# Feed-forward output: low-rank factors multiplied into the weight slices on chip, and output banks signalled one by one

## The chip, the cores and the metric

One Trainium2 chip; the kernel runs on one of its cores. The metric is the device time of one execution in microseconds (us), smaller is better. The engines are TensorE (PE, and PEld for its weight loads), VectorE (DVE), ScalarE (ACT), GpSimd (POOL) and SyncE (SP), which issues the DMAs here.

## What is computed

One layer of a sandwich of a Mamba2-like mixer and a gated feed-forward, on an input of 2 x 512 x 512 floats:

```python
x = x + layernorm(attn(layernorm(x)))       # projections, convolution, chunked scan, gate, projection back
x = x + layernorm(ffn(layernorm(x)))

def lora_linear(x, w, a, b):                # rank 16, scaling 2
    return x @ w.T + ((x @ a.T) @ b.T) * 2.0

def ffn(x):                                 # 512 -> 1376 -> 512
    h1 = lora_linear(x, w1, lora_A1, lora_B1)
    h3 = lora_linear(x, w3, lora_A3, lora_B3)
    return lora_linear(silu(h1) * h3, w2, lora_A2, lora_B2)
```

The change touches the last of these, the output of the feed-forward: g @ w2.T + ((g @ A2.T) @ B2.T) * 2, where g has 1376 channels.

## The kernel before, in words

Every engine has its program, written out in one function each, and they meet only at semaphores. Weights come as slices of 128 x 512 floats. STREAM (L99, made by stream, L81 on) is the one order in which SP loads them into a ring of four buffers, raw; a load of slice n waits until slice n - 4 has had its low part made. A product in full precision is three matmuls of rounded numbers (products3, L1247): high x high, low x high, high x low. So each raw slice is copied by ScalarE to a rounded high part and POOL subtracts this from the slice to give the low part (low, L442 on; high, L569 on). ScalarE and POOL walk through STREAM in its order too, each with a cursor that advance moves up to a given slice; what a slice waits for, everything later on that engine waits for.

The mixer takes the first 1716 us or so and is not touched. The feed-forward has two batches b of 11 tiles o, each of 128 hidden channels by 512 tokens. A tile has four slices: w1, w3, aux (the factors B1, B3 and A2) and w2. Slice A (factors A1 and A3) opens a batch, slice B2 closes it. For each tile:

- up (L1459 on), TensorE: 12 matmuls of w1, one of its low-rank factors (L1465), then the same for w3: 26 matmuls of 512 columns. They write two of three banks of PSUM in turn.
- hidden: ScalarE takes the SiLU of the first bank (L817), VectorE multiplies by the second (L1166), ScalarE copies the high part of the result y (L821), VectorE makes its low part (L1169).
- down (L1468 on), TensorE, one tile late: for each of four blocks of 128 tokens three matmuls of y with w2 into banks 3 to 6, which sum over all tiles, and two matmuls (L1483, L1484) that sum A2 times y's high and low part into bank 7. One signal, f_down, follows.

So TensorE's order is up(0), up(1), down(0), up(2), down(1) and so on. Between up(0,7) with down(0,6) and up(0,8) it turns the tokens of batch 1, 16 transposes into four uses of the three banks (L1389), which ScalarE and VectorE take out (L730, L1048). At the end of batch 0 comes the product of batch 1 with slice A (lora_low(1)), then down(0,10). ScalarE's low_high (L802) and VectorE's low_low (L1157) take its result out.

At the end of a batch ScalarE doubles and rounds bank 7 (L841), VectorE writes its low part (L1203), four matmuls with B2 (L1502) add it to banks 3 to 6, and one signal, f_end, releases VectorE's final: statistics of four blocks (L1031), their aggregates (L1036), POOL's inverse root (L504, L506, in norm_scale), the normalisation of four blocks (L1176), four adds to the residual (L1180), and SP stores each block (L429). In batch 0 down(1,0) waits until all four blocks are normalised.

Beside batch 0, VectorE does the norm and residual of batch 1 after the mixer: statistics after tile 1, residual (normalisation L1041, adds L1123) and statistics after tile 3, normalisation after tile 5. POOL's norm_scale for it stands in POOL's program at tiles 2 and 4, between slices.

ScalarE's order per tile is: w1 and w3 of the next tile, hidden, then aux and w2 of the next tile, which wait for the down of two tiles ago:

```python
                for o in range(OT):
                    if o + 1 < OT:
                        advance(("w3", b, o + 1))
                    hidden(b, o)
                    if o + 1 < OT:
                        advance(("w2", b, o + 1))
```

Of the kernel before, what the change touches and what calls it, by code (L numbers as in the profile page):

```python
# [5 lines left out]
P = 128  # L6
# [74 lines left out]
def stream():  # L81
    every = []
    for t in range(LAST + 1):
        for c in range(NC):
            every += step_slices(t, c)
            if t == 0 and c == 0:
                every.insert(0, ("dt", 0, 0))
    for b in range(BATCH):
        if b == 0:
            every.append(("A", b, 0))  # L90
        for o in range(OT):
            every += [("w1", b, o), ("w3", b, o), ("aux", b, o), ("w2", b, o)]
        if b + 1 < BATCH:
            every.append(("A", b + 1, 0))
        every.append(("B2", b, 0))
    return every
# [8 lines left out]
def build(nc, x_in, w_stream, dt_w, f_stream, params, head_rows, const_f, out):  # L105
# [4 lines left out]
    with ctx:  # L110
# [100 lines left out]
        s_aux = sem("s_aux")  # L211
        f_s2h, f_s2l, f_end = sem("f_s2h"), sem("f_s2l"), sem("f_end")
# [90 lines left out]
        AUX = lambda o: 2 + o % 2  # L303
        LOW = lambda b: 4 + b
        B2S, S2 = 6, 7
# [4 lines left out]
        def _(sp):  # L310
# [115 lines left out]
            def store(b):  # L426
                for j in range(NC):
                    sp.wait_ge(s_fin, NC * b + j + 1)
# [9 lines left out]
        def _(pool):  # L438
# [3 lines left out]
            def low(what):  # L442
# [9 lines left out]
                elif kind == "w2":  # L452
                    d = k % 2
                    pool.tensor_tensor(wo_l[:, d, :], src, wo_h[:, d, :].bitcast(fp32), ALU.subtract).then_inc(s_lo, 1)
                elif kind == "aux":
                    d = AUX(k)
# [3 lines left out]
                    up = wo_h[32:64, d, 0:AUX_A2]  # L460
                    pool.tensor_tensor(up, raw[32:64, n % RAW, 0:AUX_A2], up.bitcast(fp32), ALU.subtract).then_inc(s_aux, 1)
                    pool.wait_ge(s_aux, n_tile[a, k])
                    a2 = wo_h[:, d, AUX_A2 + 32:AUX_A2 + 64]
                    pool.tensor_tensor(a2, raw[:, n % RAW, AUX_A2 + 32:AUX_A2 + 64], a2.bitcast(fp32), ALU.subtract).then_inc(s_lo, 1)
                else:
                    row = wo_h[96:128, B2S, :]
                    pool.wait_ge(s_lo, n_lo["w2", a, OT - 1] if a + 1 == BATCH else n_lo["A", a + 1, 0])
                    pool.tensor_tensor(row, raw[96:128, n % RAW, :], row.bitcast(fp32), ALU.subtract).then_inc(s_lo, 1)
# [82 lines left out]
            for b in range(BATCH):  # L551
                advance(("A", b, 0))
                for o in range(OT):
                    if b and o == 1:
                        norm_scale(("fin", 0))
                    advance(("w2", b, o))
# [4 lines left out]
                advance(("B2", b, 0))  # L561
                pool.wait_ge(s_lo, n_lo["B2", b, 0])
            norm_scale(("fin", 1))

        @block.scalar
        def _(act):
            cursor = [0]

            def high(what):  # L569
# [17 lines left out]
                else:  # L587
                    if a == 0 and k == 0:
                        act.wait_ge(s_oh, n_oh[NU - 1, NC - 1, 1])
                    if kind == "B2":  # L590
                        d = B2S
                        if a:
                            act.wait_ge(f_end, a)
                    else:
                        d = AUX(k) if kind == "aux" else k % 2
                        if k >= 2:
                            act.wait_ge(f_down, n_tile[a, k - 2])
                        elif a:
                            act.wait_ge(f_down, n_tile[a - 1, OT - 1 if (OT - 1) % 2 == k % 2 else OT - 2])
# [212 lines left out]
            def hidden(b, o):  # L812
# [6 lines left out]
                if n > YB:  # L819
                    act.wait_ge(f_down, n - YB)  # L820
                act.copy(yT_h[:, n % YB, :, :].rearrange("p a n -> p (a n)"), sg[:, 1, :]).then_inc(f_hi, 1)  # L821

            for b in range(BATCH):
# [3 lines left out]
                advance(("w2", b, 0))  # L827
                for o in range(OT):
                    if o + 1 < OT:
                        advance(("w3", b, o + 1))  # L830
                    hidden(b, o)
                    if o + 1 < OT:
                        advance(("w2", b, o + 1))
# [3 lines left out]
                advance(("B2", b, 0))  # L837
                if b + 1 < BATCH:
                    low_high(b + 1)
                act.wait_ge(f_down, OT * (b + 1))  # L840
                act.activation(wo_h[:, S2, :], bank[7][:], ACT.Copy, scale=2.0).then_inc(f_s2h, 1)  # L841

        @block.vector
        def _(dve):
# [314 lines left out]

            def hidden(b, o):  # L1160
# [5 lines left out]
                dve.tensor_tensor(sg[:, 1, :], xp_bank(("w3", b, o))[:], sg[:, 0, :], ALU.mult).then_inc(f_g, 1)  # L1166
                dve.wait_ge(f_hi, n)
                flat = lambda t: t[:, n % YB, :, :].rearrange("p a n -> p (a n)")
                dve.tensor_tensor(flat(yT_l), sg[:, 1, :], flat(yT_h).bitcast(fp32), ALU.subtract).then_inc(f_lo, 1)  # L1169

            def final(b):
                dve.wait_ge(f_end, b + 1)
                stats(("fin", b), lambda j: bank[3 + j][:])
# [4 lines left out]
                for j in range(NC):  # L1178
# [4 lines left out]
            for b in range(BATCH):  # L1183
# [15 lines left out]
                if b + 1 < BATCH:  # L1199
                    low_low(b + 1)  # L1200
                dve.wait_ge(f_s2h, b + 1)
                part = wo_h[64:96, S2, :]
                dve.scalar_tensor_tensor(part, bank[7][64:96, :], 2.0, part.bitcast(fp32),  # L1203
                                         op0=ALU.mult, op1=ALU.subtract).then_inc(f_s2l, 1)
# [3 lines left out]
        def _(pe):  # L1208
# [250 lines left out]
            def up(b, o):  # L1459
                for n, kind in enumerate(("w1", "w3")):  # L1460
# [4 lines left out]
                    mm = pe.matmul(xp_bank((kind, b, o))[:], wo_h[:, AUX(o), n * P:(n + 1) * P], wo_h[:, LOW(b), :], start=False, stop=True)  # L1465
                mm.then_inc(f_up, 1)

            def down(b, o):  # L1468
# [3 lines left out]
                if o == 0:  # L1472
                    if b:
                        pe.wait_ge(s_nrm, NC * b)
                        pe.wait_ge(f_s2l, b)
# [3 lines left out]
                d, y = o % 2, n % YB  # L1479
                for j in range(NC):  # L1480
                    products3(bank[3 + j][:], (yT_h[:, y, j, :], yT_l[:, y, j, :]), (wo_h[:, d, :], wo_l[:, d, :]), o == 0, False)
                a2 = wo_h[:, AUX(o), AUX_A2:AUX_A2 + P]
                pe.matmul(bank[7][:], a2, yT_h[:, y, :, :].rearrange("p a n -> p (a n)"), start=o == 0, stop=False)  # L1483
                pe.matmul(bank[7][:], a2, yT_l[:, y, :, :].rearrange("p a n -> p (a n)"), start=False, stop=o == OT - 1).then_inc(f_down, 1)  # L1484

            lora_low(0)
            for b in range(BATCH):
# [11 lines left out]
                pe.wait_ge(f_s2l, b + 1)  # L1499
                pe.wait_ge(s_lo, n_lo["B2", b, 0])  # L1500
                for j in range(NC):
# [89 lines left out]
```

## Time and profile before

| | us |
|---|---|
| three runs, median | 1953.65 |
| lowest and highest | 1950.54, 1954.76 |
| the profiled execution | 1958.33 |
| its span, first to last instruction | 1956.5 |

The profile has one execution. Times in its rows count from the start of the span. A row of the timeline is start, length, engine, line, operation, output and inputs, and in brackets how long the engine was idle before it and what released it. A matmul's length is that from entering the array to leaving it, and the next one enters before; the start of one to the start of the next is what one costs. The mean clock that TensorE was granted is 0.977 of full speed.

### The profile page before, as it was taken

Reading aid. Unit: us, or ns where it says so; the run is one execution under the profiler, and the core shown is the slowest. Engines: PE = TensorE matmul, PEld = TensorE weight load, DVE = VectorE, ACT = ScalarE, POOL = GpSimd, SP = SyncE. Lnnn points to the kernel's source line nnn. Section 1 sums busy time; section 2 is a strip of 40 time slices with the busy share of each in tenths; the row PEclk is TensorE's granted clock in tenths of the full one; section 3 lists DMA queues with packets and bytes.
Section 4 is the critical chain, followed back from the end, with each engine's and each line's share of the span. In section 5 each row is a group of like instructions: output and inputs, shape, how many; then the busy total and the mean of one; then the engine's idle time right before and its main releaser. Section 6 shows DMA issues by size and latency. Waiting matters only on the chain.

```text
span 1956.5 us, 28006 instructions
## 1 busy us (share of the span) xinstructions
PE 1835.0 (94%) x9936; PEld 1481.5 (76%) x9936; DVE 1359.2 (69%) x2124; ACT 1301.0 (66%) x2528; POOL 783.8 (40%) x632
## 2 busy tenths in 40 slices
PE   6788999999999999999999999999999989899897
PEld 5566788878887888787878787878788867687685
DVE  5478778777778778787878777868786867532312
ACT  4677868676768676767677677868777774333332
POOL 3132434343434343344434343434344433445452
PEclk8899999999999999999999999999999999899999
DMA  4334533352435242524262435242534352133342
GB/s 137 123 95 141 142 114 106 108 133 97 122 106 156 92 127 97 164 87 133 87 167 94 125 95 136 85 135 85 164 95 130 89 183 76 28 97 97 119 119 70
DMA packets 134249, 222.95 MB, mean 114 GB/s; under 512 B 11616, under 2 KB 65632, under 8 KB 125664
## 3 DMA queue, kind: packets, MB, share of 16 engines
q1 hardware_dynamic: 134112, 221.17, 37.2%
q8 instruction: 80, 1.31, 0.3%
q14 instruction: 57, 0.47, 0.1%
HBM read 215.88 MB, written 5.24 MB: 113 GB/s over the span
## 4 chain that ended last, share of the span: by engine, by line
PE 70%; ACT 13%; DVE 6%; issue 4%; DMA 4%; POOL 2%; SPq 0%; POOLq 0%; DVEq 0%; ACTq 0%
PE bank L1249 18%; PE bank L1251 18%; PE bank L1250 18%; PE bank L1306 4%; ACT pm L646 4%; PE bank L1316 4%; DMA raw<-w_stream 4%; PE bank L1288 2%; PE bank L1298 2%; ACT sw_h L578 1%; ACT sg L676 1%; POOL yT_l L487 1%; ACT L632 1%; POOL sw_l L449 1%; DVE bank L914 1%
## 5 line engine op out<-in xcount | busy, mean ns | idle before, releaser
L449 POOL TENSOR_TENSOR sw_l<-raw,sw_h 128x512 fp32r<-128x512 f32 x334 | 433.3, 1303 | 847.4 <-ACT sw_h L578 847.2
L1249 PE MATMUL bank<-xT_h,sw_h 128*128 128x512 f32 x1336 | 549.3, 411 | 7.5 <-DVE x_ch L945 3.9
L1251 PE MATMUL bank<-xT_l,sw_h 128*128 128x512 f32 x1336 | 525.7, 393 | 0.0
L1250 PE MATMUL bank<-xT_h,sw_l 128*128 128x512 f32 x1336 | 525.4, 393 | 0.0
L857 DVE SCALAR_TENSOR_TENSOR x_ch<-bank,cpar,x_ch 128x511 f32<-128x511 f32 (+2 forms) x384 | 287.0, 748 | 116.3 <-ACT x_ch L627 107.2
L646 ACT ACTIVATE pm<-pm,gs 128x128 f32<-128x128 f32 x1024 | 320.2, 394 | 0.0
L1249 PEld LDWEIGHTS bank<-xT_h,sw_h 128*128 128x128 f32 x1336 | 254.3, 190 | 71.4 <-issue 17.6
L1250 PEld LDWEIGHTS bank<-xT_h,sw_l 128*128 128x128 f32 x1336 | 254.6, 191 | 56.8 <-issue 7.5
L1251 PEld LDWEIGHTS bank<-xT_l,sw_h 128*128 128x128 f32 x1336 | 253.8, 190 | 55.4
L1249 PE MATMUL bank<-wo_h,yT_h 128*128 128x512 f32 x600 | 242.2, 404 | 13.0 <-POOL yT_l L487 13.0
L1251 PE MATMUL bank<-wo_l,yT_h 128*128 128x512 f32 x600 | 236.0, 393 | 0.0
L1250 PE MATMUL bank<-wo_h,yT_l 128*128 128x512 f32 x600 | 235.4, 392 | 0.0
L627 ACT ACTIVATE x_ch<-bank,cpar 128x512 f32<-128x512 f32 x128 | 99.1, 774 | 199.2 <-PE bank L1251 199.2
L487 POOL TENSOR_TENSOR yT_l<-x_ch,yT_h 128x512 fp32r<-128x512 f32 x128 | 164.5, 1302 | 145.6 <-ACT yT_h L667 145.0
L578 ACT CAST sw_h<-raw 128x512 fp32r<-128x512 f32 x334 | 202.0, 611 | 17.8 <-DMA raw<-w_stream 9.4
L1306 PE MATMUL bank<-pm,xdt 128*64 128x128 f32 x2048 | 144.5, 285 | 9.7 <-DVE x_ch L920 4.7
L902 DVE TENSOR_TENSOR pm<-pm,cb 128x1024 f32<-128x1024 f32 x128 | 151.6, 1226 | 0.3 <-ACT pm L654 0.3
L1249 PEld LDWEIGHTS bank<-wo_h,yT_h 128*128 128x128 f32 x600 | 113.7, 190 | 41.4 <-issue 19.6
L945 DVE TENSOR_TENSOR x_ch<-bank,x_ch 128x512 f32<-128x512 f32 x128 | 88.3, 690 | 76.4 <-ACT bank L636 75.7
L1306 PEld LDWEIGHTS bank<-pm,xdt 128*64 128x64 f32 x2048 | 113.2, 140 | 33.5 <-issue 23.5
L1251 PEld LDWEIGHTS bank<-wo_l,yT_h 128*128 128x128 f32 x600 | 113.6, 189 | 24.9
L1250 PEld LDWEIGHTS bank<-wo_h,yT_l 128*128 128x128 f32 x600 | 113.9, 190 | 22.1
(116 smaller groups left out, 2547.2 us busy)
## 6 DMA issues: line engine op xcount, KB each, us to landing
raw<-w_stream SPq DMA_DIRECT2D x352, 256.0 KB, 3.4
pm<-css SPq DMA_DIRECT2D x64, 1024.0 KB, 4.8
ebc<-ecs SPq DMA_DIRECT2D x96, 256.0 KB, 4.7
raw<-f_stream SPq DMA_DIRECT2D x92, 256.0 KB, 2.8
acc<-x_in SPq DMA_DIRECT2D x8, 256.0 KB, 4.7
gsd<-acc SPq DMA_DIRECT2D x2, 1024.0 KB, 4.9
gs<-gsd SPq DMA_DIRECT2D x16, 128.0 KB, 2.9
x_ch<-x_in SPq DMA_DIRECT2D x8, 256.0 KB, 6.0
```

The source lines that it names most:

```text
L449: pool.tensor_tensor(sw_l[:, d, :], src, sw_h[:, d, :].bitcast(fp32), ALU.subtract).then_inc(s_lo, 1)
L487: pool.tensor_tensor(yT_l[:, d, :, :], x_ch[:, w % 3, 4 * h:4 * h + 4, tok(c)], yT_h[:, d, :, :].bitcast(fp32), ALU.subtract).then_inc(s_y ...
L578: act.copy(sw_h[:, SLOT[what], :], src).then_inc(s_hi, 1)
L627: act.activation(conv_of(u, k), xp_bank(("x", u, k))[:], ACT.Identity, bias=cpar[:, d, 5 * k + 4:5 * k + 5], scale=cpar[:, d, 5 * k + 3:5 ...
L646: last = act.activation(pm[:, d, h, :], pm[:, d, h, :], ACT.Relu, bias=gs[:, u % 2, R_CS + c, h:h + 1], scale=-1.0)
L857: dve.scalar_tensor_tensor(dst[:, sh:], src[:, 0:SEQ - sh], cpar[:, d, w:w + 1], dst[:, sh:], op0=ALU.mult, op1=ALU.add).then_inc(s_tap, 1)
L902: dve.tensor_tensor(part, part, cb[:, c:c + 1, :].to_broadcast([P, HH, CHUNK]), ALU.mult).then_inc(s_pm, 1)
L945: dve.tensor_tensor(dst, xp_bank(("gate", w, k))[:], dst, ALU.mult).then_inc(s_yg, 1)
L1249: pe.matmul(to, lh, rh, start=first, stop=False)
L1250: pe.matmul(to, ll, rh, start=False, stop=False)
L1251: return pe.matmul(to, lh, rl, start=False, stop=last)
L1306: mm = pe.matmul(YD[j * HD:(j + 1) * HD, tok(n // 2)], xdt[:, head * HD:(head + 1) * HD], pm[:, pair(u, c) % 2, head, :], start=True, stop ...
```

## The change

- The product of A2 (16 x 128 of a tile) and B2 (16 x 512) is made by TensorE at the end of each up, one matmul into bank 7 (signal f_low2). VectorE's with_low_rank doubles it and adds it to the raw slice w2 in place (signal f_w2); ScalarE and POOL then make that slice's high and low parts as before. The two matmuls of A2 with y, ScalarE's and VectorE's steps on bank 7 and the four closing matmuls are gone.
- STREAM is reordered: w2 of a tile comes after the aux of the next; A of batch 1 comes ahead of w2(0,10); B2 is loaded once, behind aux(0,0). The programs of ScalarE and POOL follow: ScalarE converts the next tile's aux before hidden and this tile's w2 after it; before w2(0,10) it does A and low_high(1).
- A2 lies in aux as rows, three rounded copies for the split, so POOL's two operations on aux become one of 32 x 384.
- down signals after each of its four blocks; VectorE's final takes the statistics of a block when its bank is signalled. In batch 1 POOL does the adds of blocks 0 and 1 (signal s_finp), VectorE those of blocks 2 and 3.

```diff
@@ -89,10 +89,14 @@
         for o in range(OT):
-            every += [("w1", b, o), ("w3", b, o), ("aux", b, o), ("w2", b, o)]
+            every += [("w1", b, o), ("w3", b, o), ("aux", b, o)]
+            if (b, o) == (0, 0):
+                every.append(("B2", b, o))
+            if o:
+                every.append(("w2", b, o - 1))
...
-        every.append(("B2", b, 0))
+        every.append(("w2", b, OT - 1))
@@ -208,8 +212,7 @@
-        s_aux = sem("s_aux")
-        f_s2h, f_s2l, f_end = sem("f_s2h"), sem("f_s2l"), sem("f_end")
+        f_low2, f_w2, s_finp = sem("f_low2"), sem("f_w2"), sem("s_finp")
...
         def xp_order():
@@ -300,9 +303,14 @@
         def conv_of(u, k):
...
-        AUX = lambda o: 2 + o % 2
+        def w2_at(b, o):
+            return (OT * b + o) % 2
+
+        def aux_at(b, o):
+            return 2 + (OT * b + o) % 2
+
...
-        B2S, S2 = 6, 7
+        B2S = 6
@@ -425,7 +433,10 @@
             def store(b):
...
-                    sp.wait_ge(s_fin, NC * b + j + 1)
+                    if b and j < 2:
+                        sp.wait_ge(s_finp, j + 1)
+                    else:
+                        sp.wait_ge(s_fin, j + 1 if b == 0 else NC + j - 1)
@@ -450,22 +461,21 @@
                 elif kind == "w2":
-                    d = k % 2
+                    d = w2_at(a, k)
...
                 elif kind == "aux":
-                    d = AUX(k)
+                    d = aux_at(a, k)
...
-                    up = wo_h[32:64, d, 0:AUX_A2]
-                    pool.tensor_tensor(up, raw[32:64, n % RAW, 0:AUX_A2], up.bitcast(fp32), ALU.subtract).then_inc(s_aux, 1)
-                    pool.wait_ge(s_aux, n_tile[a, k])
-                    a2 = wo_h[:, d, AUX_A2 + 32:AUX_A2 + 64]
-                    pool.tensor_tensor(a2, raw[:, n % RAW, AUX_A2 + 32:AUX_A2 + 64], a2.bitcast(fp32), ALU.subtract).then_inc(s_lo, 1)
+                    rows = wo_h[32:64, d, 0:AUX_A2 + P]
+                    pool.tensor_tensor(rows, raw[32:64, n % RAW, 0:AUX_A2 + P], rows.bitcast(fp32), ALU.subtract).then_inc(s_lo, 1)
+                    pool.wait_ge(s_lo, n_lo[what])
...
-                    row = wo_h[96:128, B2S, :]
-                    pool.wait_ge(s_lo, n_lo["w2", a, OT - 1] if a + 1 == BATCH else n_lo["A", a + 1, 0])
-                    pool.tensor_tensor(row, raw[96:128, n % RAW, :], row.bitcast(fp32), ALU.subtract).then_inc(s_lo, 1)
+                    rows = wo_h[64:96, B2S, :]
+                    pool.wait_ge(s_lo, n_lo["aux", a, k])
+                    pool.tensor_tensor(rows, raw[64:96, n % RAW, :], rows.bitcast(fp32), ALU.subtract).then_inc(s_lo, 1)
+                    pool.wait_ge(s_lo, n_lo[what])
...
             def advance(what):
@@ -553,14 +563,18 @@
                 for o in range(OT):
...
-                    advance(("w2", b, o))
+                    advance(("aux", b, o))
+                    if o:
+                        advance(("w2", b, o - 1))
...
-                advance(("B2", b, 0))
-                pool.wait_ge(s_lo, n_lo["B2", b, 0])
+                advance(("w2", b, OT - 1))
...
+            for j in range(2):
+                pool.wait_ge(s_nrm, NC + j + 1)
+                pool.tensor_tensor(acc[:, 1, j, :], x_ch[:, 2, j, :], acc[:, 1, j, :], ALU.add).then_inc(s_finp, 1)
...
         def _(act):
@@ -589,14 +603,15 @@
                     if kind == "B2":
...
-                        if a:
-                            act.wait_ge(f_end, a)
+                    elif kind == "aux":
+                        d = aux_at(a, k)
+                        if n_tile[a, k] > 2:
+                            act.wait_ge(f_low2, n_tile[a, k] - 2)
...
-                        d = AUX(k) if kind == "aux" else k % 2
-                        if k >= 2:
-                            act.wait_ge(f_down, n_tile[a, k - 2])
-                        elif a:
-                            act.wait_ge(f_down, n_tile[a - 1, OT - 1 if (OT - 1) % 2 == k % 2 else OT - 2])
+                        d = w2_at(a, k)
+                        act.wait_ge(f_w2, n_tile[a, k])
+                        if n_tile[a, k] > 2:
+                            act.wait_ge(f_down, NC * (n_tile[a, k] - 2))
...
             def advance(what):
@@ -817,28 +832,27 @@
-                    act.wait_ge(f_down, n - YB)
+                    act.wait_ge(f_down, NC * (n - YB))
...
             for b in range(BATCH):
...
-                advance(("w2", b, 0))
+                advance(("aux", b, 0))
+                if b == 0:
+                    advance(("B2", 0, 0))
                 for o in range(OT):
...
-                        advance(("w3", b, o + 1))
+                        advance(("aux", b, o + 1))
...
-                    if o + 1 < OT:
-                        advance(("w2", b, o + 1))
+                    if o + 1 == OT and b + 1 < BATCH:
+                        advance(("A", b + 1, 0))
+                        low_high(b + 1)
+                    advance(("w2", b, o))
...
-                advance(("B2", b, 0))
-                if b + 1 < BATCH:
-                    low_high(b + 1)
-                act.wait_ge(f_down, OT * (b + 1))
-                act.activation(wo_h[:, S2, :], bank[7][:], ACT.Copy, scale=2.0).then_inc(f_s2h, 1)
...
         def _(dve):
@@ -1157,6 +1171,15 @@
+            def with_low_rank(b, o):
+
+                n = n_tile[b, o]
+                at = PLACE["w2", b, o]
+                dve.wait_ge(f_low2, n)
+                dve.wait_ge(s_raw[at % RAW], 16 * (at // RAW + 1))
+                w2 = raw[:, at % RAW, :]
+                dve.scalar_tensor_tensor(w2, bank[7][:], 2.0, w2, op0=ALU.mult, op1=ALU.add).then_inc(f_w2, 1)
+
             def hidden(b, o):
@@ -1164,18 +1187,24 @@
+                with_low_rank(b, o)
...
+            def final_source(b):
+                def of(j):
+                    dve.wait_ge(f_down, NC * (n_tile[b, OT - 1] - 1) + j + 1)
+                    return bank[3 + j][:]
+                return of
+
             def final(b):
-                dve.wait_ge(f_end, b + 1)
-                stats(("fin", b), lambda j: bank[3 + j][:])
+                stats(("fin", b), final_source(b))
...
-                for j in range(NC):
+                for j in range(2 * b, NC):
@@ -1198,10 +1227,6 @@
-                dve.wait_ge(f_s2h, b + 1)
-                part = wo_h[64:96, S2, :]
-                dve.scalar_tensor_tensor(part, bank[7][64:96, :], 2.0, part.bitcast(fp32),
-                                         op0=ALU.mult, op1=ALU.subtract).then_inc(f_s2l, 1)
@@ -1462,8 +1487,15 @@
-                    mm = pe.matmul(xp_bank((kind, b, o))[:], wo_h[:, AUX(o), n * P:(n + 1) * P], wo_h[:, LOW(b), :], start=False, stop=True)
+                    mm = pe.matmul(xp_bank((kind, b, o))[:], wo_h[:, aux_at(b, o), n * P:(n + 1) * P], wo_h[:, LOW(b), :], start=False, stop=True)
...
+                n = n_tile[b, o]
+                if n == 1:
+                    pe.wait_ge(s_lo, n_lo["B2", 0, 0])
+                    pe.wait_ge(s_acc, n_acc[NU - 1, 2])
+                else:
+                    pe.wait_ge(f_w2, n - 1)
+                pe.matmul(bank[7][:], wo_h[:, aux_at(b, o), AUX_A2:AUX_A2 + P], wo_h[:, B2S, :], start=True, stop=True).then_inc(f_low2, 1)
...
             def down(b, o):
@@ -1472,16 +1504,13 @@
-                        pe.wait_ge(f_s2l, b)
...
-                d, y = o % 2, n % YB
+                d, y = w2_at(b, o), n % YB
...
-                    products3(bank[3 + j][:], (yT_h[:, y, j, :], yT_l[:, y, j, :]), (wo_h[:, d, :], wo_l[:, d, :]), o == 0, False)
-                a2 = wo_h[:, AUX(o), AUX_A2:AUX_A2 + P]
-                pe.matmul(bank[7][:], a2, yT_h[:, y, :, :].rearrange("p a n -> p (a n)"), start=o == 0, stop=False)
-                pe.matmul(bank[7][:], a2, yT_l[:, y, :, :].rearrange("p a n -> p (a n)"), start=False, stop=o == OT - 1).then_inc(f_down, 1)
+                    products3(bank[3 + j][:], (yT_h[:, y, j, :], yT_l[:, y, j, :]), (wo_h[:, d, :], wo_l[:, d, :]),
+                              o == 0, o == OT - 1).then_inc(f_down, 1)
...
             for b in range(BATCH):
@@ -1496,11 +1525,6 @@
-                pe.wait_ge(f_s2l, b + 1)
-                pe.wait_ge(s_lo, n_lo["B2", b, 0])
-                for j in range(NC):
-                    mm = pe.matmul(bank[3 + j][:], wo_h[:, S2, tok(j)], wo_h[:, B2S, :], start=False, stop=True)
-                mm.then_inc(f_end, 1)
...
 def kernel(L0_attn_hidden_states, L0_attn_in_proj_w, L0_attn_conv_w, L0_attn_conv_b, L0_attn_dt_bias, L0_attn_D,
@@ -1568,10 +1592,10 @@
-        for part in range(4):
-            f_stream[at + 2][0:n, AUX_A2 + 32 * part:AUX_A2 + 32 * part + RANK] = a2[:, rows].T
+        for part in range(3):
+            f_stream[at + 2][32 * part:32 * part + RANK, AUX_A2:AUX_A2 + n] = a2[:, rows]
...
-    for part in range(4):
+    for part in range(3):
...
```

## Rows read from the trace of the kernel before

**Rows 1.** Page: busy time, share of the span, instructions

```profile
PE 1835.0 (94%) x9936; PEld 1481.5 (76%) x9936; DVE 1359.2 (69%) x2124; ACT 1301.0 (66%) x2528; POOL 783.8 (40%) x632
```

**Rows 2.** TensorE's waits, 1716 to 1957 us: total, times, longest

```profile
PE bank L1465 <- POOL wo_h L464: 5.0, 2, 4.0
PE bank L1249 <- POOL sw_l L449: 3.3, 2, 2.5
PE bank L1502 <- DVE wo_h L1203: 2.8, 2, 1.4
PE bank L1389 <- DVE xT_l L1048: 1.2, 1, 1.2
```

**Rows 3.** Windows: length, busy PE, PEld, DVE, ACT, POOL, PEclk, DMA, GB/s

```profile
1860.00:1880.00 20.00, 20.00 (x90) 16.57 (x89) 2.77 (x4) 6.81 (x12) 11.33 (x12) 1.00 0.46 122
```

**Rows 4.** Timeline, ScalarE: SiLU of tiles (0,0) (0,1) (0,7) (0,10) (1,0) (1,1) (1,10)

```profile
1725.64 0.60 ACT L817 ACTIVATE sg<-bank 128x512 f32<-128x512 f32 x1 [3.26 <-PE bank L1465]
1732.87 0.60 ACT L817 ACTIVATE sg<-bank 128x512 f32<-128x512 f32 x1 [3.17 <-PE bank L1465]
...
1791.61 0.60 ACT L817 ACTIVATE sg<-bank 128x512 f32<-128x512 f32 x1 [3.65 <-PE bank L1465]
...
1822.24 0.60 ACT L817 ACTIVATE sg<-bank 128x512 f32<-128x512 f32 x1 [4.70 <-PE bank L1465]
1841.36 0.60 ACT L817 ACTIVATE sg<-bank 128x512 f32<-128x512 f32 x1 [1.21 <-PE bank L1465]
1853.48 0.60 ACT L817 ACTIVATE sg<-bank 128x512 f32<-128x512 f32 x1 [2.48 <-PE bank L1465]
...
1935.08 0.60 ACT L817 ACTIVATE sg<-bank 128x512 f32<-128x512 f32 x1 [4.70 <-PE bank L1465]
```

**Rows 5.** Tile wo_h: ns min/median/max of one, first and last start

```profile
L1483 PE MATMUL bank<-yT_h,wo_h x22: 389/389/389, 1735.4 to 1940.8; 128*128 128x512 f32 x22
```

**Rows 6.** Timeline: operations that stand for the relay's steps

```profile
1721.08 0.75 DVE L968 SCALAR_TENSOR_TENSOR acc<-bank,rst,acc 128x512 f32<-128x512 f32 x1
...
1756.03 1.29 POOL L454 TENSOR_TENSOR wo_l<-raw,wo_h 128x512 fp32r<-128x512 f32 x1
...
1935.71 0.69 DVE L1166 TENSOR_TENSOR sg<-bank,sg 128x512 f32<-128x512 f32 x1 [7.00 <-ACT sg L817]
...
1936.44 0.62 ACT L821 CAST yT_h<-sg 128x512 fp32r<-128x512 f32 x1 [0.76 <-DVE sg L1166]
```

**Rows 7.** Page, DMA issues: count, KB each, median us to landing

```profile
raw<-f_stream SPq DMA_DIRECT2D x92, 256.0 KB, 2.8
```

**Rows 8.** One line's instructions, 1700 to 1957 us: ns min/median/max

```profile
L1123 DVE TENSOR_TENSOR acc<-acc,x_ch x4: 676/678/1808, 1756.1 to 1759.0; 128x512 f32<-128x512 f32 x4
```

**Rows 9.** Chain that ended last, 1766 to 1770 us: start, us, what

```profile
1766.62 0.43 PE bank L1249
...
1769.60 0.43 PE bank L1250
1770.03 0.23 PE bank L1251
```

**Rows 10.** Timeline, TensorE: the fourth block of transposes

```profile
1797.25 0.66 PE L1389 MATMUL bank<-cf,x_ch 128*128 128x128 f32 x4 [1.19 <-DVE xT_l L1048]
```

**Rows 11.** Timeline around the junction of the batches

```profile
1824.82 1.27 POOL L449 TENSOR_TENSOR sw_l<-raw,sw_h 128x512 fp32r<-128x512 f32 x1 [5.41 <-ACT sw_h L578]
...
1829.28 0.60 ACT L802 ACTIVATE wo_h<-bank 128x512 fp32r<-128x512 f32 x1 [4.02 <-PE bank L1251]
```

**Rows 12.** Timeline of the last norm

```profile
1944.03 2.49 DVE L1031 BATCH_NORM_STATS2 stat<-bank 128x6 f32<-128x512 f32 x4 [1.28 <-PE bank L1502]
1946.56 0.38 DVE L1036 BATCH_NORM_AGGREGATE mv<-stat 128x2 f32<-128x6 f32 x4
...
1948.47 2.97 DVE L1176 TENSOR_SCALAR x_ch<-bank,mv,lnr 128x512 f32<-128x512 f32 x4 [1.54 <-POOL lnr L506]
1951.35 2.49 DVE L1180 TENSOR_TENSOR acc<-x_ch,acc 128x512 f32<-128x512 f32 x4
```

## The prediction

> **What bounds the kernel now.** The busy shares come first: TensorE is busy for 1835.0 of 1956.5 us [rows 1]. So I looked for the stretch that the edit touches, the feed-forward from about 1716 us on, and for TensorE's waits there: 12.3 us in seven waits, the longest 4.0, 2.5 and 1.4 us [rows 2]. Away from those waits the stretch 1860 to 1880 is busy for all of its 20 us at full clock [rows 3]: there only fewer matmuls help. After 1941 us TensorE has nothing to do, and a chain of small steps sets the end [rows 12].
>
> I call T(b,o) the start of ScalarE's SiLU of batch b, tile o [rows 4]; it follows the last up matmul at once. From T(1,1) = 1853.48 to T(1,10) = 1935.08 nine tiles take 81.60 us, 9.07 each. A tile is 26 up matmuls, 12 down matmuls and 2 for the low-rank sum, so 40: 0.227 us a matmul. The 389 ns that a row shows for one is its length in a pipeline, not its price.
>
> **Fewer matmuls.** The two low-rank matmuls per tile [rows 5] become one, which makes the product of A2 and B2: 39 instead of 40, 0.227 us saved a tile. The four closing matmuls of each batch go too. This is worth 22 x 0.227 = 5.0 us only where TensorE sets the time, so I follow T from wait to wait.
>
> **The new relay.** Each w2 slice now goes: SiLU, VectorE's product, VectorE's new sum (product from PSUM x 2 + raw slice), ScalarE's high part, POOL's low part, TensorE. The trace has no such sum. The nearest rows are 0.69 us for a PSUM and SBUF product of the same size and 0.75 us for the form scalar_tensor_tensor of the same size, with one PSUM and one SBUF input [rows 6]; nothing excludes a little over, so 0.69 to 0.80, and I take 0.75, the same operation. From T: the first product ends at 1.32 (1935.71 - 1935.08 + 0.69), the sum at 2.11, ScalarE's copy (0.62, as L821) at 2.77, POOL's (1.29) at 4.13, TensorE at T + 4.3. TensorE wants that slice after the next tile's up, right behind the next T, which is 39 x 0.227 = 8.84 later: T + 8.9. So 4.6 us cover it in an ordinary tile. VectorE's low part of y comes behind the sum, but waits for ScalarE's copy until T + 1.98 anyway: 0.12 us later, covered the same way. Behind w2 on ScalarE are queued the next w1, w3 and aux, done by T + 5 and wanted from T + 11.8. On SP the four-slot ring now reloads w2's slot after POOL's step at T + 4.1, and every later load is queued behind it; with 2.8 us to landing [rows 7] it is there at T + 7, wanted at T + 10.2. One B2 load, its copy (0.6 on ScalarE) and its low part (1.3 on POOL) go altogether, hidden. POOL's two small aux operations become one, plus waits for its own result: within 0.3 us either way, hidden.
>
> **Start.** T(0,1) - T(0,0) is 7.23 us. Of it 26 matmuls are 5.9 and 1.0 is a wait for aux(0,1) (the shorter of L1465's two [rows 2]), which ScalarE converts after the SiLU. Now it is converted before: 27 matmuls, 6.12 us. Gain 1.11 us. Two tiles more give 0.45: at T(0,3) -1.56.
>
> **The wait of 2.5 us before w1(0,5)** comes from POOL, which sits in the norm of batch 1 until VectorE's residual and statistics are through. That chain starts at T(0,3), so it moves by -1.56; the sum adds 0.12. One of the residual's adds took 1808 ns where the others take 678 [rows 8], while POOL converted slices (L454 at 1756.03 [rows 6]); fewer POOL operations now fall there, one instead of three; between 0 and -1.1, I take -0.3. So w1(0,5) comes 1.74 us earlier, and TensorE's wait grows by what else it saves. -1.74.
>
> **Transposes at tile 7.** Tiles 6 and 7 are a matmul shorter each: -2.19 at T(0,7). The fourth transpose starts 5.64 us after T(0,7) (1797.25 [rows 10]), since ScalarE first waits for the down sums and then converts two slices. Now it converts one, by T + 2.75, and the transposed block is there at about T + 3.3; ScalarE to TensorE takes 1.36 (0.6 + 0.7 and hand-offs): T + 4.66, gain 0.98, of which TensorE's own work (ready at T + 4.2) takes nothing back. So T(0,8) is at -3.17, and two tiles on T(0,10) at -3.62.
>
> **Junction of the batches.** The low-rank product of batch 1 starts at T(0,10) + 4.0 in both (POOL at 1824.82 [rows 11]). But w2(0,10) is now queued on ScalarE behind low_high(1), which waits for that product. From low_high (1829.28) to T(1,0) (1841.36) the trace has 12.08 us. Now: 0.53 + 0.62 + 0.07 + 1.29 + 0.15 = 2.66 to the first down matmul, 38 matmuls 8.61, restart and latency 0.3: 11.57. TensorE idles for some 2.85 us of it. After 2.5 us of idle before w1(0,5) the trace shows matmuls at 0.43 us, the 1.2 GHz level, from 1766.62 to 1769.60, eight of them [rows 9]: 8 x 0.20 = 1.6 us. I add this: 13.17, so T(1,0) is at -3.62 + 1.09 = -2.53. The Trainium skill (TensorE: Matmul & The Clock Gate, "HAM oscillation — how this bites in real kernels") holds that only a longer idle gap takes the clock down, which speaks against my 1.6; by it T(1,0) would be at -4.13.
>
> From T(1,0) to T(1,1) stand 12.12 us, with 4.0 of wait for aux(1,1) [rows 2], converted after a SiLU chain that itself waits for VectorE's final norm of batch 0. Now aux(1,1) comes before: 27 matmuls, 6.12. -6.00, so -8.53. Late next is w2(1,0): final norm, product, sum, ScalarE, POOL end about 0.3 us after TensorE wants it: -8.23. Nine tiles: -2.04, so -10.27 at T(1,10).
>
> **Tail.** The aggregate of statistics ends at 1946.94, T(1,10) + 11.86 [rows 12]. Now the relay brings TensorE in at T + 4.3, twelve matmuls end at 7.3, the fourth statistics (the first three run beside the matmuls) at 7.95, the aggregates at 8.36: -3.5. Of the last four adds (0.62 each) two go to POOL, which would give 1.24 by durations. But POOL's second add (1.3, from 2.2 to 3.5 us after the norm's start at 1948.47) is under way when VectorE's first is due at 2.9, and the 1808 ns add shows what that does [rows 8]: 0.6 lost, 0.6 kept. The Trainium skill (SBUF — State Buffer, "Who interferes with whom") says the same from the other side: whichever two-input operation starts second waits for the whole of the first; had VectorE started first, 1.24 would stand. Tail -4.1.
>
> **Sum:** -10.27 - 4.1 = -14.4 us. It is made against the profiled execution, 1958.33 us (span 1956.5), which is 4.7 above the median of the three runs, 1953.65; I take the same difference from the median: 1939.3.
>
> **Rivals.**
> - No half clock at the junction: 1.6 less, 1937.7. For it: the 1.4 us wait there now (L1502 [rows 2]) is followed by matmuls at full clock, T(1,0) included. Against: the eight slow ones [rows 9] after a shorter idle. Chance 0.17.
> - Waits come back: norm and relay eat the gains before T(1,1), and only the 22 matmuls (5.0) and the tail (4.1) stay: 1944.6. For it: five engines hand over at the junction, and I place w2(1,0) within 0.3 us. Chance 0.18.
> - Slower: the relay is exposed in every tile. Place: TensorE's wait for w2(b,o) at each down. It decides from a relay of 8.9 us (I get 4.3); at 10.4 it costs 1.5 x 22 = 33 us, so 1972. For it: three in-order queues, and the copy on ScalarE stands ahead of the next slices. Against: the chain's rows [rows 6] add up to half of the cover. Chance 0.04.
> - The change does not pay, as when each earlier T only lengthens the norm's waits and the tail's banks give nothing: within 0.2%, 1952. Chance 0.04.
>
> **Numbers.** My forecast has 0.57. The range takes the low end from no half clock (-1.6), adds not held (-0.6), the residual freed (-0.8) and 2 us spread of runs: 1934; the high end from a doubled clock loss (+1.6), no gain at the transposes (+1), w2(1,0) a microsecond late and the spread, which also reaches the second rival: 1946. A measurement can tell 0.2%, 3.9 us. Faster 0.92, same 0.04, slower 0.04.
>
> **What would show it.** In the profile after: tiles of batch 1 at 8.84 us instead of 9.07; no wait of TensorE for aux; new waits for POOL's wo_l at w2(0,10) (2.85 us), w2(1,0) (0.3) and w2(1,10) (1.5 us); the wait before w1(0,5) near 3; VectorE's sum at 0.75 x 22; matmuls at 0.43 us after the junction; from T(1,10) to the last aggregate 8.4 us; one VectorE add at the end held behind POOL. It is wrong if TensorE waits for w2 in ordinary tiles, or if T(1,1) has moved by less than 6 us.

## The result, and the profile after

| | before | after |
|---|---|---|
| median of the runs, us | 1954.2 (4 runs) | 1932.41 (4 runs, 1926.24 to 1934.71) |
| ratio, 95% interval | | 0.9888, 0.9868 to 0.9909 |
| the profiled execution, its span | 1958.33, 1956.5 | 1934.71, 1932.9 |
| first SiLU of the feed-forward | 1725.64 | 1719.16 |
| from there to the end of the span | 230.9 | 213.8 |

The time fell by 21.8 us where I had forecast 14.4. The last two lines say where to look: only 17.1 of the 23.6 us between the two spans lie in the feed-forward. The other 6.5 were gone before its first SiLU, in the mixer, which the change does not touch.

The timeline of ScalarE after, the SiLUs of the same seven tiles as [rows 4]:

```profile
1719.16 0.60 ACT L832 ACTIVATE sg<-bank 128x512 f32<-128x512 f32 x1 [0.47 <-PE bank L1490]
...
1725.28 0.60 ACT L832 ACTIVATE sg<-bank 128x512 f32<-128x512 f32 x1 [1.05 <-PE bank L1490]
...
1782.56 0.60 ACT L832 ACTIVATE sg<-bank 128x512 f32<-128x512 f32 x1 [4.66 <-PE bank L1490]
...
1811.82 0.60 ACT L832 ACTIVATE sg<-bank 128x512 f32<-128x512 f32 x1 [6.22 <-PE bank L1490]
...
1830.33 0.60 ACT L832 ACTIVATE sg<-bank 128x512 f32<-128x512 f32 x1 [2.99 <-PE bank L1490]
...
1836.45 0.60 ACT L832 ACTIVATE sg<-bank 128x512 f32<-128x512 f32 x1
...
1916.15 0.60 ACT L832 ACTIVATE sg<-bank 128x512 f32<-128x512 f32 x1 [6.22 <-PE bank L1490]
```

Counted from T(0,0), what each mark gained on [rows 4], beside the forecast:

| mark | forecast | measured |
|---|---|---|
| T(0,1) | -1.11 | -1.11 |
| T(0,7) | -2.19 | -2.57 |
| T(0,10) | -3.62 | -3.94 |
| T(1,0) | -2.53 | -4.55 |
| T(1,1) | -8.53 | -10.55 |
| T(1,10) | -10.27 | -12.45 |
| end | -14.4 | -17.1 |

From T(1,2) on the tiles take 8.84 us each (eight from 1845.43 to 1916.15), where they took 9.07. TensorE's waits after, 1690 to 1957 us:

```profile
PE bank L1274 <- POOL wo_l L465: 3.8, 2, 2.6
PE bank L1274 <- POOL sw_l L460: 3.4, 2, 2.4
PE bank L1274 <- POOL yT_l L497: 2.6, 1, 2.6
PE bank L1414 <- DVE xT_l L1062: 0.9, 2, 0.5
```

Against [rows 2] the waits for aux (5.0 us) and for the closing matmuls (2.8) are gone. In their place come two for wo_l, the low part of w2: 2.6 us at w2(0,10) and 1.2 at w2(1,10). The wait for yT_l belongs to the end of the mixer and is in both. The longest wait for sw_l, before w1(0,5), stayed at 2.4 us, where I had forecast near 3. VectorE's new sum takes 0.68 us, less than the 0.75 taken for it. One line's instructions:

```profile
L1181 DVE SCALAR_TENSOR_TENSOR raw<-bank,raw x22: 672/680/692, 1720.4 to 1917.4; 128x512 f32<-128x512 f32 x22
```

The last norm after, from the timelines of VectorE and POOL:

```profile
1921.22 2.74 DVE L1045 BATCH_NORM_STATS2 stat<-bank 128x6 f32<-128x512 f32 x4 [2.37 <-PE bank L1276]
1923.88 0.36 DVE L1050 BATCH_NORM_AGGREGATE mv<-stat 128x2 f32<-128x6 f32 x4
...
1925.71 2.96 DVE L1205 TENSOR_SCALAR x_ch<-bank,mv,lnr 128x512 f32<-128x512 f32 x4 [1.47 <-POOL lnr L516]
1926.60 2.48 POOL L577 TENSOR_TENSOR acc<-x_ch,acc 128x512 f32<-128x512 f32 x2 [0.92 <-DVE x_ch L1205]
...
1928.60 1.64 DVE L1209 TENSOR_TENSOR acc<-x_ch,acc 128x512 f32<-128x512 f32 x2
```

The aggregates end 8.1 us after T(1,10) (forecast 8.4, before 11.9 [rows 12]), and the adds 4.5 us after the start of the normalisation (before 5.4). POOL's second add runs until 1929.08; VectorE's first started at 1928.60, and its two took 1.64 us where four took 2.49 before, 0.62 each.

### The profile page after: what moved, and what is told of

The parts are those of the page before. It is cut to its first block, busy times and chain, and to the rows that moved or that the text cites. A ratio compares the mean times of both kernels' runs of the same rounds, so it can differ in the third digit from the quotient of the medians.

```text
span 1932.9 us, 27978 instructions
## 1 busy us (share of the span) xinstructions
PE 1823.6 (94%) x9906; PEld 1473.7 (76%) x9906; DVE 1372.6 (71%) x2142; ACT 1300.2 (67%) x2525; POOL 786.4 (41%) x611
## 4 chain that ended last, share of the span: by engine, by line
PE 70%; ACT 13%; DVE 6%; issue 4%; DMA 4%; POOL 2%; SPq 0%; DVEq 0%; ACTq 0%; POOLq 0%
PE bank L1274 19%; PE bank L1276 18%; PE bank L1275 18%; ACT pm L661 5%; PE bank L1331 4%; PE bank L1341 4%; DMA raw<-w_stream 4%; PE bank L1313 2%; PE bank L1323 2%; ACT sw_h L592 1%; ACT sg L691 1%; POOL yT_l L497 1%; ACT L647 1%; DVE bank L928 1%; DVE x_ch L871 1%
## 5 line engine op out<-in xcount | busy, mean ns | idle before, releaser
L965 DVE TENSOR_REDUCE ssum<-sg 128x128 f32<-128x1024 f32 x64 | 126.6, 1978 | 5.6 <-ACT sg L691 5.6
```

The lines of the kernel that those rows point to most:

```text
L965: dve.tensor_reduce(ssum[:, c % 2, :], sg[:].rearrange("p h (k n) -> p n (h k)", k=4), AX.X, ALU.add).then_inc(s_red, 1)
```

## Is the mixer faster? The two kernels again

No edit in either.

Expected of the kernel before, run again: 

> The kernel before, unchanged, run again with a profile. Theory 1 (the part of the change that the feed-forward does not account for is variation between executions): its mixer, up to the first SiLU of the feed-forward at 1725.64 us in the profile of before, ends anywhere between about 1717 and 1728, while the feed-forward from there to the end of the span takes 230.9 us again, within 1.5. Theory 2 (the changed program also runs its mixer faster): 1725.6 within 1 us again. Ratio 1.000 in both.

Expected of the changed kernel, run again: 

> The changed kernel, unchanged, run again. Theory 1: its mixer ends between 1717 and 1728 again with no lead over the kernel before, the feed-forward takes 213.8 us within 1.5, and with five rounds the ratio comes near 0.9912 (17.1 us) rather than 0.9888. Theory 2: mixer end at 1719 within 1 us and ratio 0.988.

Expected of the changed kernel, a third time: 

> The changed kernel, unchanged, a third time, so that the next two are compared with it on one chip. The feed-forward from the first SiLU to the end takes 213.8 us within 1.5, as in both looks before; of the two places with slow matmuls behind a wait (tile 5, junction) at least one shows them. The mixer ends anywhere between 1708 and 1728.

| | ratio to before, interval | T(0,0) | T(0,0) to end |
|---|---|---|---|
| before again | 1.0002 (0.9976 to 1.0027) | 1708.08 | 231.7 |
| changed, again | 0.9919 (0.9882 to 0.9955) | 1723.52 | 213.8 |
| changed, third | 0.9922 (0.9907 to 0.9936) | 1722.72 | 213.8 |

The first SiLU of the kernel before, run again, from its timeline:

```profile
1708.08 0.60 ACT L817 ACTIVATE sg<-bank 128x512 f32<-128x512 f32 x1 [3.23 <-PE bank L1465]
```

It comes 17.6 us ahead of the same program's in [rows 4]. So the mixer's length varies between executions by as much as the whole effect, and by more than the 1717 to 1728 that I expected: over all fourteen profiled executions, of kernels with the same mixer, it ended between 1708.1 and 1730.3. The feed-forward of the changed kernel took 213.76 us each of three times, that of the kernel before 230.9 and 231.7. The change is worth 17.1 to 17.9 us by the profiles, and 15 to 16 by the two repeated ratios; the other 6 of the first ratio's 22 fit the mixer's variation.

Most of it enters between 100 and 260 us, where the two executions of the kernel before part by some 10.5 us. A row of windows (columns as in [rows 3]) and TensorE's waits there, first execution:

```profile
100.00:200.00 100.00, 83.76 (x480) 64.98 (x479) 78.84 (x131) 77.27 (x152) 27.73 (x21) 0.93 0.41 126
```

```profile
PE bank L1298 <- DVE ebc L910: 9.3, 4, 4.9
PE bank L1288 <- DVE st L934: 4.9, 3, 3.0
```

and the second execution:

```profile
100.00:200.00 100.00, 85.40 (x521) 67.28 (x521) 82.68 (x137) 81.97 (x163) 30.25 (x23) 0.98 0.46 145
```

```profile
PE bank L1288 <- DVE st L934: 5.1, 2, 3.0
PE bank L1298 <- DVE ebc L910: 4.0, 3, 2.2
```

One wait differs by 5.3 us, and the mean clock granted is 0.93 against 0.98. Whether a late transfer into ebc starts this or the clock does is open; no run here takes them apart.

## The half clock: which wait pays

The first two profiles of the changed kernel have the same idle times of TensorE: 2.4 us before w1(0,5) and 2.63 us before down(0,10). The matmuls behind them differ. The chain of the first profile, behind the wait at tile 5:

```profile
1758.70 0.42 PE bank L1274
1759.12 0.43 PE bank L1275
...
1761.68 0.43 PE bank L1274
1762.11 0.23 PE bank L1275
```

Behind the junction it has none: three matmuls there start within 0.54 us.

```profile
1821.43 0.47 PE L1274 MATMUL bank<-wo_h,yT_h 128*128 128x512 f32 x1 [2.63 <-POOL wo_l L465]
1821.74 0.39 PE L1275 MATMUL bank<-wo_h,yT_l 128*128 128x512 f32 x1
1821.97 0.39 PE L1276 MATMUL bank<-wo_l,yT_h 128*128 128x512 f32 x1
```

The timeline and the chain of the second profile (again), at the junction:

```profile
1824.21 0.47 PE L1274 MATMUL bank<-wo_h,yT_h 128*128 128x512 f32 x1 [2.63 <-POOL wo_l L465]
```

```profile
1825.48 0.43 PE bank L1274
...
1827.61 0.43 PE bank L1276
```

Here tile 5 has none. The steps say it too: T(0,5) - T(0,4) and T(1,0) - T(0,10) are 13.09 and 18.51 in the first profile, 11.47 and 20.11 in the second, 13.08 and 18.53 in the third. Each time one place pays 1.6 us: the same sum of 31.6. I had charged both.

It is no rule that one of the two pays. Of the kernels below, aux_late has slow matmuls at both places, in its chain at tile 5 and at the junction:

```profile
1762.27 0.43 PE bank L1275
1762.70 0.43 PE bank L1276
...
1826.23 0.43 PE bank L1275
1826.66 0.43 PE bank L1276
```

Its steps there are 13.63 and 20.17 us. In junction_swap, with 2.36 us before w1(0,5) and 2.63 us before up(1,0), neither place has any. What decides it is open.

## Tail: adds on POOL, banks one by one

```diff
-                    if b and j < 2:
-                        sp.wait_ge(s_finp, j + 1)
...
-                pool.tensor_tensor(acc[:, 1, j, :], x_ch[:, 2, j, :], acc[:, 1, j, :], ALU.add).then_inc(s_finp, 1)
...
-                for j in range(2 * b, NC):
+                for j in range(NC):
```

> The changed kernel with all four last adds on VectorE again, none on POOL. By the profile after (1.64 us for two adds, the first held behind POOL's second) the four adds take 2.49 from the end of the normalisation: 0.8 us slower than the changed kernel at the end. If POOL's adds cost nothing and gained their full durations, 1.24 slower; if they gained nothing, the same.

From T(1,10) to the end 17.66 us against 16.77: 0.9 slower, with the four adds in 2.49:

```profile
1923.57 2.49 DVE L1203 TENSOR_TENSOR acc<-x_ch,acc 128x512 f32<-128x512 f32 x4
```

By durations two adds of 0.62 moved away should give 1.24; 0.9 came. The ratio, 0.9909 (0.9878 to 0.994), cannot show this: its interval is some 12 us wide.

```diff
-                    dve.wait_ge(f_down, NC * (n_tile[b, OT - 1] - 1) + j + 1)
+                    dve.wait_ge(f_down, NC * n_tile[b, OT - 1])
```

> The changed kernel, but the final statistics wait for the last of the four banks instead of each for its own. Theory: at the end of batch 1 three of four statistics (0.62 us each) come back onto the path, 1.9 us slower; at the end of batch 0 the same delay of VectorE reaches w2(1,0), whose wait of 0.1 us in the profile after grows by up to 1.9: between 1.9 and 3.8 us slower in all. Rival: one signal for four banks costs only the hand-off, under 0.5 us.

The tail took 18.58 us, 1.8 more, and T(1,1) - T(1,0) 7.88 instead of 6.12, 1.8 more: 3.5 us in the feed-forward (217.30), ratio 0.9927 (0.9899 to 0.9954). The theory holds, both halves. The statistics now start behind the last matmul, in VectorE's timeline:

```profile
1919.67 2.49 DVE L1045 BATCH_NORM_STATS2 stat<-bank 128x6 f32<-128x512 f32 x4 [4.42 <-PE bank L1276]
```

And TensorE waits 1.6 us before down(1,0), for w2(1,0), in the timeline of all engines:

```profile
1831.55 1.26 POOL L465 TENSOR_TENSOR wo_l<-raw,wo_h 128x512 fp32r<-128x512 f32 x1 [4.40 <-ACT wo_h L615]
...
1832.87 0.59 ACT L832 ACTIVATE sg<-bank 128x512 f32<-128x512 f32 x1
...
1832.91 0.47 PE L1274 MATMUL bank<-wo_h,yT_h 128*128 128x512 f32 x1 [1.58 <-issue]
```

The second row is T(1,1). It no longer follows the last up matmul at once (that one, L1490, started at 1830.71): the SiLU stands on ScalarE behind conversions that were late too. So a delay of down(1,0) shows in the step before T(1,1), not in the one after it.

## The order of aux, and the relay's slack

```diff
-                        advance(("aux", b, o + 1))
+                        advance(("w3", b, o + 1))
                     hidden(b, o)
```

> The changed kernel, but ScalarE converts the next tile's aux after hidden again, as before the change; all else stays. Read between SiLUs, not by the whole time. Theory: the waits for aux come back, T(0,1) - T(0,0) rises from 6.12 to about 7.2 and T(1,1) - T(1,0) from 6.12 to about 12 (or 13.3 with slow matmuls behind the wait), 7 to 8 us in all; ordinary tiles stay at 8.84. Rival: the reordering is not what removed these waits, and both stay at 6.12.

This kernel and the next two ran once each; only their steps are read. T(0,1) - T(0,0) is 7.13, as expected. T(1,1) - T(1,0) is 8.50, not 12: the reordering bought only 2.4 of the 6.0 us that I gave it there. TensorE's waits in this kernel show 2.1 where before had 4.0:

```profile
PE bank L1490 <- POOL wo_h L472: 2.8, 2, 2.1
```

What is the rest? The next kernel, late_and_once, has this edit and that of the banks at once.

> aux_late and banks_at_once together: aux of the next tile converted after hidden, and the final statistics wait for the last bank. It asks what the 6.0 us between T(1,0) and T(1,1) were. Theory (aux(1,1) then waits for VectorE's final norm of batch 0, so the two edits add; the forecast gave all 6.0 to the order of aux, but part belongs to the norm that now ends earlier): T(1,1) - T(1,0) is 8.5 + 1.8 = 10.3 us, near the 12.1 of before. Rival (the two hide each other, the later one alone counts): 8.5 again. The tail takes 18.6 in both.

T(1,1) - T(1,0) is 11.78, with six matmuls at 0.43 behind the wait (1.3 us), so 10.5 without them; the tail is 18.56. Its waits:

```profile
PE bank L1490 <- POOL wo_h L472: 4.6, 2, 3.9
```

The two edits add: 2.1 and 3.9 of wait. So the 6.0 us were three things: 2.4 the order of aux, 1.8 the statistics taken bank by bank, through VectorE's earlier end of the norm, and about 1.3 the slow matmuls behind the wait (the chain of before has six pieces of 0.43 us from 1849.17 on), which went with it. Of the 0.5 left, 0.35 is a pause of TensorE ahead of up(1,1) in the kernel before: its matmuls there start at 1840.93, 1841.44 and 1841.74. The part of the slow matmuls is not fixed: the second execution of the kernel before has twelve of them behind the same wait of 4.0 us, and 13.23 us for the whole step.

```diff
+                dve.scalar_tensor_tensor(pm[:, 0, 0:4, :].rearrange("p a n -> p (a n)"), bank[7][:], 2.0, w2, op0=ALU.mult, op1=ALU.add)
                 dve.scalar_tensor_tensor(w2, bank[7][:], 2.0, w2, op0=ALU.mult, op1=ALU.add).then_inc(f_w2, 1)
```

> The changed kernel with VectorE's sum done twice in each relay, once into scratch, 0.65 us more per tile. Theory (the relay is covered by half in ordinary tiles and exposed only at w2(1,0) and w2(1,10)): steps of ordinary tiles stay at 8.84, the step after T(1,1) grows from 8.98 to about 9.6 or, where VectorE's delay adds, 10.3, and the tail from T(1,10) grows from 16.8 to 17.4. Rival (the relay has next to no slack): ordinary tiles grow by 0.65 each, 14 us in all.

Ordinary tiles stay at 8.84: the relay has its slack there. The tail grew to 17.37 (0.6), and T(1,1) - T(1,0) to 6.69 (0.6). The step after T(1,1) moved only to 9.01. TensorE's new wait of 0.45 us stands before down(1,0), where I had placed it; I had only looked for it in the wrong step, since T(1,1) is late with it, as with the banks at once.

## Taking the two waits away

```diff
                     if b == 0 and o == 2:
                         norm_scale(("attn", 1))
-                    if b == 0 and o == 4:
+                    if b == 0 and o == 5:
                         norm_scale(("mid", 1))
```

> The changed kernel, but POOL's inverse root for the middle norm of batch 1 stands one tile later in its program, behind the slices of tile 5. Theory: TensorE's wait of 2.4 us before w1(0,5) goes, T(0,5) - T(0,4), 11.5 or 13.1 in the looks at the changed kernel, becomes 8.84, and with it the slow matmuls there; if a wait earlier spares the junction its slow matmuls, the junction shows 20.1 here. Rival: POOL's later norm delays the tokens of batch 1, and the wait comes back at the transposes of tile 7 (11.6 rises to 14).

T(0,5) - T(0,4) is 8.84, the transposes stay at 11.58, and the junction shows 19.87 with five slow matmuls. The feed-forward takes 210.84 us, 2.9 less; ratio to before 0.9874 (0.9837 to 0.991).

```diff
+        every.append(("w2", b, OT - 1))
         if b + 1 < BATCH:
             every.append(("A", b + 1, 0))
-        every.append(("w2", b, OT - 1))
...
                     hidden(b, o)
+                    advance(("w2", b, o))
                     if o + 1 == OT and b + 1 < BATCH:
                         advance(("A", b + 1, 0))
                         low_high(b + 1)
-                    advance(("w2", b, o))
...
+                down(b, OT - 1)
                 if b + 1 < BATCH:
                     lora_low(b + 1)
-                down(b, OT - 1)
```

> The changed kernel, but w2(0,10) comes ahead of A and low_high of batch 1 in the stream and on ScalarE, and TensorE does down(0,10) before lora_low(1). Theory: TensorE waits once, for about 1.6 us from the end of down(0,9), as at w2(1,10), instead of 1.1 and 2.6 us; T(1,0) - T(0,10), 18.5 or 20.1 in the looks at the changed kernel, becomes about 16.2; the slow matmuls that some looks show behind the 2.6 us do not come. Rival: the idle time only moves, since up(1,0) must wait for low_high and low_low of batch 1: no gain.

T(1,0) - T(0,10) is 18.65: the wait moved, as the rival said, though to another place. ScalarE takes w1(1,0) behind low_high(1), which waits for TensorE, so up(1,0) waited 2.6 us. TensorE's waits, 1690 to 1940 us:

```profile
PE bank L1274 <- POOL sw_l L460: 5.0, 2, 2.6
```

T(1,1) - T(1,0) rose to 6.88. The feed-forward takes 213.06 us, 0.7 less; ratio 0.9901 (0.987 to 0.9932). So the next kernel also has:

```diff
                     if o + 1 == OT and b + 1 < BATCH:
-                        advance(("A", b + 1, 0))
+                        advance(("w3", b + 1, 0))
                         low_high(b + 1)
...
                 stats(("fin", b), final_source(b))
+                if b + 1 < BATCH:
+                    low_low(b + 1)
...
-                if b + 1 < BATCH:
-                    low_low(b + 1)
                 final(b)
```

> As junction_swap, and ScalarE now converts w1(1,0) and w3(1,0) ahead of low_high(1), and VectorE takes the statistics ahead of low_low(1). Theory (in junction_swap a third hand-off, POOL's w1(1,0) behind ScalarE's low_high(1), took the place of the removed one, 2.6 us): T(1,0) - T(0,10) falls from 18.65 there to 16.2, T(1,1) - T(1,0) back to 6.12. Rival: TensorE's wait only moves on to down(1,0), whose step after T(1,1) grows from 9.0 by 1 to 2.4 us, since VectorE's norm bounds the junction.

T(1,0) - T(0,10) is 15.77, better than the 16.2 of theory and with no slow matmul, but T(1,1) - T(1,0) is 7.13: TensorE now waits 0.9 us before down(1,0), as the rival said, and the mark T(1,1) is late with it. In all 210.40 us; ratio 0.9872 (0.9843 to 0.99).

> junction_swap2 and norm_later together. If the two gains add, the feed-forward from the first SiLU to the end takes 213.8 - 3.0 (norm_later, as measured) - 2.3 to 4 (junction, more where the slow matmuls go too) = about 207.5 to 208.5 us, some 5.5 to 6 less than the changed kernel, and the ratio to the kernel before is near 0.988 where the changed kernel's is near 0.991. If the slow matmuls come wherever one wait is left, 1.6 less than that.

The feed-forward took 207.77 us, 6.0 less than the changed kernel and within the expectation: the gains add. TensorE's waits of this kernel, 1690 to 1940 us, of which the first is the mixer's:

```profile
PE bank L1274 <- POOL yT_l L497: 2.6, 1, 2.6
PE bank L1274 <- POOL wo_l L465: 2.4, 2, 1.2
PE bank L1274 <- issue: 0.9, 1, 0.9
PE bank L1414 <- DVE xT_l L1062: 0.9, 2, 0.5
```

Its ratio to before is 0.9887 (0.9868 to 0.9907), against 0.9922 (0.9907 to 0.9936) of the changed kernel on the same chip: the fastest feed-forward of this study, though ratios of the whole time (0.9872 for junction_swap2, 0.9874 for norm_later) don't rank the versions among themselves.

## Why the prediction was right and wrong

- **Fewer matmuls**: right. Tiles went from 9.07 to 8.84 us, as worked out.
- **Start**: right to 0.01 us. With aux late it comes back.
- **Tile 5 and transposes**: right in kind. w1(0,5) came 2.13 us earlier, not 1.74: the four residual adds fell from 3.61 to 2.50 us, none held for 1808 ns now, but the normalisation before them grew from 2.34 to 2.89. The transposes gave 0.92, not 0.98.
- **The sum at 0.75 us**: 0.68. The kernel before had a nearer row than the one I took: L1203 is the same operation with a constant as scalar, and takes 0.69.
- **Junction, "I add this: 13.17"**: this step failed. The idle time came (2.63, forecast 2.85), but I charged slow matmuls to it and left those at tile 5, as if an idle time of some length had them always. In two of three profiles of the changed kernel the junction has none, and tile 5 has them; in the third it is the other way round. This is 1.6 of the 2.7 us by which the feed-forward's sum was too small. The rival without the half clock (1937.7) describes the first profile's junction and not the second's, so which of the two came out in the result was luck. The Trainium skill (TensorE: Matmul & The Clock Gate, "What's actually happening") has the monitor running free of the kernel, so that the same work can fall differently; the three profiles agree, with 2.63 us of idle followed once by slow matmuls and twice by none.
- **T(1,0) to T(1,1), -6.00**: right in size, wrong in cause, as the aux_late and late_and_once kernels show. The size was luck in part: from the second execution of the kernel before the same step would have gained 7.1.
- **Tail, -4.1**: -4.7. The mechanism was right, the add held behind POOL too, but held for 0.4 us instead of 0.6, and the aggregates came 0.3 earlier.
- **The slower rival**: an exposed relay. A doubled sum left ordinary tiles at 8.84, so it was far off. The new wait at w2(1,0), forecast at 0.3, costs 0.14: the step after T(1,1) is 8.98.
- **The range, "2 us spread of runs"**: this is the step that put its low end at 1934.0 and left 1932.41 outside. Three runs of before spanned 4 us; with more, the same program spanned 1941.57 to 1964.23. The mechanisms gave 14.4 and the feed-forward 17.1, which the low end still covers; the rest of the first result's 21.8 us I could not have drawn from the edit, but a wider spread belonged in the range. The two later ratios, 0.9919 and 0.9922, give 1937.8 and 1938.4 on the 1953.65 that I started from, near my 1939.3 and inside the range. By these figures the mixer's variation, and not the edit, put the first result outside.

## What to carry to other kernels

Work out a change from mark to mark inside the stretch that it touches, and read the result there as well: on a kernel of 2 ms whose untouched part varies by 1%, the changed kernel's stretch was the same to 0.01 us in three profiles while the whole time was not. Look where the engine itself waits and not only at a mark on another engine: T(1,1) moved for two different reasons. A wait has several causes in a row; the size of a gain says nothing of which edit made it, and undoing one edit at a time does. When a stage is moved on an in-order queue, list what now stands behind it: the first swap at the junction moved its wait onto w1(1,0), because a copy stood behind one that waited for TensorE.

## What the runs showed of the hardware

- After an idle time of 2.4 to 2.6 us TensorE ran five to eight matmuls at 0.43 us, the 1.2 GHz level, in some executions and none in others, at the same place of the same program. After the 1.1 us wait alone no profile shows them. Behind the waits of 3.1 to 4.0 us in the feed-forward all five cases show them, six to twelve matmuls (before, before_again, aux_late, and two in late_and_once).
- Two executions of one program differed by 17.6 us in the same stretch of work, with the mean clock granted from 100 to 200 us at 0.93 and 0.98.
- An add of VectorE with both inputs in SBUF, issued while POOL's add ran, ended only behind it: 1.64 us for two, where two take 1.24.
